# Graph attention with logarithms of edge counts added to the scores, and TensorE working in pairs of units

**Profile.** How to read it: one execution, slowest core, us unless ns; L and a number is a source line. 1 busy time by engine, 2 the same in 40 slices (tenths; PEclk the granted TensorE clock), 3 DMA queues, 4 the chain that set the end, 5 groups by cost and what they waited for, 6 DMA issues and landing times. The chain is left out here.

```text
span 4859.2 us, 99130 instructions
## 1 busy us (share of the span) xinstructions
PE 3569.0 (73%) x30228; PEld 2717.8 (56%) x30233; DVE 3241.7 (67%) x8172; ACT 1362.0 (28%) x2732; POOL 1016.7 (21%) x1062
## 2 busy tenths in 40 slices
PE   4777769663554554544559999889999799989996
PEld 2333358652444444444435555555555499968996
DVE  6998967675455555555437777557777677757776
ACT  2444434000111111111125655546555400010000
POOL 0000000003777777777700000000000000000000
PEclk8999979785555555555559999989999699978998
DMA  2343336442222222222211112022211211112110
GB/s 58 101 121 101 109 134 236 181 157 75 65 64 64 64 70 63 70 63 70 51 43 68 67 68 71 32 75 68 67 67 61 66 52 47 48 45 72 53 48 27
DMA packets 234284, 371.97 MB, mean 77 GB/s; under 512 B 167983, under 2 KB 177317, under 8 KB 234198
## 3 DMA queue, kind: packets, MB, share of 16 engines
q1 hardware_dynamic: 196438, 266.57, 17.1%
q0 software_dynamic: 34160, 83.88, 6.1%
q10 hardware_dynamic: 3600, 20.48, 1.0%
HBM read 270.92 MB, written 99.93 MB: 76 GB/s over the span
## 5 line engine op out<-in xcount | busy, mean ns | idle before, releaser
L1184 POOL DMA_INDIRECT en_got<-edge_q,en_now x928 | 919.9, 991 | 293.8 <-issue 271.7
L1384 PE MATMUL en_t<-ident,en_got 128*128 128x128 f32 x928 | 258.7, 434 | 678.2 <-DVE en_got L1276 678.1
L1384 PEld LDWEIGHTS en_t<-ident,en_got 128*128 128x128 f32 x928 | 166.1, 217 | 734.3 <-DVE en_got L1276 734.3
L467 PE MATMUL cnt_ps<-cnt_hot_l,cnt_hot_k 128*128 128x400 bf16 x1600 | 337.6, 350 | 148.0 <-DVE cnt_hot_l L430 132.0
L1977 PE MATMUL r0s_ps<-hp,r0s_bits 128*128 128x194 bf16 x5000 | 418.6, 247 | 10.3 <-DVE r0s_bits L1937 10.3
L1977 PEld LDWEIGHTS r0s_ps<-hp,r0s_bits 128*128 128x128 f16 x5000 | 418.1, 98 | 10.7 <-issue 10.4
L1977 PE MATMUL r1s_ps<-hp,r1s_bits 128*128 128x192 bf16 x5000 | 414.9, 246 | 10.3 <-DVE r1s_bits L1937 10.3
L1977 PEld LDWEIGHTS r1s_ps<-hp,r1s_bits 128*128 128x128 f16 x5000 | 414.4, 97 | 10.8 <-issue 10.5
L1392 PEld LDWEIGHTS en_o<-en_w2s,en_hid 128*128 128x128 f32 x1856 | 417.4, 333 | 0.0
L1392 PE MATMUL en_o<-en_w2s,en_hid 128*128 128x64 f32 x1856 | 413.5, 411 | 0.0
L1276 DVE TENSOR_TENSOR en_got<-en_got,p (+1 forms) x232 | 160.8, 693 | 359.7 <-ACTq L1428 323.1
(11 more groups left out here) (414 smaller groups left out, 6163.3 us busy)
## 6 DMA issues: line engine op xcount, KB each, us to landing
count_panels<-cnt_panel SPq DMA_DIRECT2D x25, 800.0 KB, 3.4
type_panels<-cnt_panel SPq DMA_DIRECT2D x25, 800.0 KB, 5.1
source_rows<-cnt_panel SPq DMA_DIRECT2D x25, 800.0 KB, 8.3
c0s_panel<-count_panels SPq DMA_DIRECT2D x25, 800.0 KB, 4.4
count_rows<-c0s_rows ACTq DMA_DIRECT2D x25, 800.0 KB, 3.4
c1s_panel<-count_panels SPq DMA_DIRECT2D x25, 800.0 KB, 6.3
c1s_rows<-count_rows SPq DMA_DIRECT2D x25, 800.0 KB, 8.0
a0s_no_row<-count_rows SPq DMA_DIRECT2D x25, 800.0 KB, 5.6
```

The source lines that it names most:

```text
L467: last = pe.matmul(ps[u][:, c * CUT:c * CUT + LO], halves[:, c, :], lows, start=fresh, stop=True, skip_group_check=True)
L1184: pool.indirect_dma_start(out=got[:, i, j, :], out_offset=None, in_=k.q[:, :], in_offset=bass.IndirectOffsetOnAxis(ap=now[i][:, j:j + 1], ...
L1384: last = pe.transpose(tps[i % 2][:, j * P:(j + 1) * P], got[:, i, j, :], k.ident[:, :])
```

**Starting point.**

- time, median of 2 runs: 4858.13 us (4854.02 to 4862.24)
- the profiled execution: its time, its span: 4860.89 us, 4859.2 us
- granted TensorE clock, mean of the span: 0.797
- first attention layer (a0s), transposes: 2538.6 to 3128.9 us of the span
- TensorE (PE) busy over the span: 3569.0 us (73%)
- VectorE (DVE) busy: 3241.7 us (67%)
- ScalarE (ACT) busy: 1362.0 us (28%)
- attention, VectorE `weigh` (L1752), 768-column form, per layer: 200 operations of all forms; 192.0 us
- attention, ScalarE `line` (L1622), per layer: 325 operations, 184.8 us

**Reference program.**

```python
def _transformer_conv(x, src, dst, wq, bq, wk, bk, wv, bv, ws, bs):   # H = 2 heads, C = 64
    q = (x @ wq + bq).reshape(n, H, C)
    k = (x @ wk + bk).reshape(n, H, C)
    v = (x @ wv + bv).reshape(n, H, C)
    alpha = jnp.einsum('ehc,ehc->eh', q[dst], k[src]) / jnp.sqrt(jnp.asarray(C, x.dtype))
    amax = jax.ops.segment_max(alpha, dst, num_segments=n)
    amax = jnp.where(jnp.isfinite(amax), amax, 0.0)
    ex = jnp.exp(alpha - amax[dst])
    denom = jax.ops.segment_sum(ex, dst, num_segments=n)
    a = ex / (denom[dst] + 1e-16)
    out = jax.ops.segment_sum(a[:, :, None] * v[src], dst, num_segments=n)
    return out.mean(axis=1) + x @ ws + bs

h = _transformer_conv(x, edge_index[0], edge_index[1], l1_wq, ...)
h = _transformer_conv(h, edge_index[0], edge_index[1], l2_wq, ...)
```

**Modification.**

`weigh` and the mask go. Since n * exp(s) = exp(s + ln n), the logarithm of the count is added to the score before the maximum, and the exponential's own accumulator gives the denominator. In the first layer ScalarE makes the logarithms (`log`, four quarters of 800 columns a window) and VectorE bends those of zero counts to a large negative number (`make`, four quarters); they are stored in HBM in f32, and the second layer loads them. `line` is shared: VectorE takes units 3, 7 and 12 in the first layer, and 1, 3, 5, 7, 9 and 12 in the second. TensorE does two `turn`s, then the two `sum_up`s of the pair before; the last `sum_up` of a window comes after the first two `turn`s of the next. The scores of the next window come in the first five pairs. The chunks of the exponential are 2, 4, 4 and 3 units, before 3, 4, 3 and 3. The copies in SBUF are doubled. Three parts of the kernel now load ScalarE's function tables by hand.

```diff
@@ count_edges and add_and_norm, ScalarE, at the start of the block
+            act.preload_act_table_set("sqrt_and_others")
@@ attention
-        CHUNK = [(0, 3), (3, 7), (7, 10), (10, NU)]
+        CHUNK = [(0, 2), (2, 6), (6, 10), (10, NU)]
+        by_v = [3, 7, 12] if first else [1, 3, 5, 7, 9, 12]
+        by_a = [j for j in range(NU) if j not in by_v]
-        ext = [sb(f"ext{u}", [P, 4 * P], F32) for u in range(2)]
+        ext = [[sb(f"ext{u}{t}", [P, 4 * P], F32) for t in range(2)] for u in range(2)]
+        PAIRS = [range(j, min(j + 2, NU)) for j in range(0, NU, 2)]
@@ ScalarE
+            act.preload_act_table_set("natural_log_exp_and_others")
-                    last = act.activation(seen[u][:, h, a:b], seen[u][:, h, a:b], ACT.Exp, bias=less[u][:, h:h + 1])
+                    last = act.activation(seen[u][:, h, a:b], seen[u][:, h, a:b], ACT.Exp, bias=less[u][:, h:h + 1],
+                                          accum_out=den[u][:, h, c:c + 1])
+            def log(w, u, i):
...
+                act.activation(logs[u][:, cols], rows[u][:, cols], ACT.Ln, bias=tiny[:, 0:1],
+                               scale=math.e).then_inc(logged, 1)
             def window(w, u, following):
...
+                for j in range(NU):
+                    if j == NU - 1 and not last_one:
+                        power(w + 1, 1 - u, 0)
+                    if j in by_a:
                         line(w, u, j)
+                    if j == 0 and not first_one:
+                        take_out(w - 1, 1 - u)
+                    if j in (0, 2, 6):
+                        power(w, u, (0, 2, 6).index(j) + 1)
+                    if first and following is not None and j in LOG_AT:
+                        log(w + 2, u, LOG_AT.index(j))
+            LOG_AT = [3, 4, 7, 8]
+            if first:
...
+                for w in range(2):
+                    for i in range(QUARTERS):
+                        log(w, w, i)
@@ TensorE
-            NEXT = {0: 2, 1: 3, 3: 4, 5: 5, 7: 6}
+            NEXT = {0: (0, 1), 1: (2, 3), 2: (4,), 3: (5,), 4: (6,)}
-                if more:
-                    score(w + 1, 1 - u, 0)
-                    score(w + 1, 1 - u, 1)
-                for j in range(NU):
-                    turn(w, u, j)
-                    if j >= 1:
-                        sum_up(w, u, j - 1)
...
-                sum_up(w, u, NU - 1)
+                for p, units in enumerate(PAIRS):
+                    for j in units:
+                        turn(w, u, j)
+                    if p == 0 and not first_one:
+                        sum_up(w - 1, 1 - u, NU - 1)
+                    for j in PAIRS[p - 1] if p else ():
+                        sum_up(w, u, j)
+                    if p == 1 and not first_one:
+                        turn_back(w - 1, 1 - u)
+                    for i in NEXT.get(p, ()) if not last_one else ():
+                        score(w + 1, 1 - u, i)
@@ VectorE
                     last = v.tensor_tensor_reduce(seen[u][:, h, c:c + wd], sps[(u + i) % 2][h][:, 0:wd],
-                                                  no_row[u][:, c:c + wd], 1.0, -3.0e38, ALU.subtract, ALU.max,
+                                                  logs[u][:, c:c + wd], 1.0, -3.0e38, ALU.add, ALU.max,
                                                   most[u][:, h, i:i + 1])
-            def weigh(w, u, c):
...
+            def make(w, u, i):
...
+                v.scalar_tensor_tensor(logs[u][:, cols], logs[u][:, cols], -NEG, logs[u][:, cols], ALU.mult,
+                                       ALU.min).then_inc(made, 1)
-            def mask(w, u):
...
+                if NU - 1 in by_v and not (isinstance(w, int) and w == 0):
+                    line(w - 1, 1 - u, NU - 1)
+                lines_to(1)
                 veils(0, 1)
-                weigh(w, u, 1)
+                lines_to(3)
                 veils(2)
                 if not (isinstance(w, int) and w == 0):
                     finish(w - 1, 1 - u, (w + 1) * TOP + (w - 1) * FINISH)
+                lines_to(5)
                 veils(3)
-                weigh(w, u, 2)
+                making(0)
+                lines_to(7)
                 veils(4)
-                weigh(w, u, 3)
+                making(1)
+                lines_to(9)
                 veils(5, 6)
                 if more:
                     own.at((w + 1) * TOP + w * FINISH)
                     find_top(w + 1, 1 - u)
-                if following is not None:
-                    mask(w + 2, u)
+                lines_to(NU)
+                making(2)
+                making(3)
```

More of the change, by code:

```diff
@@ L5 @@
 import itertools
+import math
 F32 = mybir.dt.float32
@@ L135, in allocate @@
     k.best = nc.dram_tensor("edge_best", [NP, D], F32).ap()
+    k.logs = nc.dram_tensor("count_logs", [W, P, NP], F32).ap()
     k.packed = nc.dram_tensor("type_panels", [W, P, W, P], U16).ap()
@@ L1513, in _, with attention @@
                 v.tensor_copy(k.kt[:, c:c + wd], qk[2 + s % 2][:, 0:wd]).then_inc(k_kept, 1)
-def attention(nc, k, name):
+def attention(nc, k, first, name):
     with ExitStack() as ctx:
@@ L1529, in attention @@
         NU = len(UNIT)
-        CHUNK = [(0, 3), (3, 7), (7, 10), (10, NU)]
+        CHUNK = [(0, 2), (2, 6), (6, 10), (10, NU)]
         NC = len(CHUNK)
         chunk_of = [c for c, (a, b) in enumerate(CHUNK) for _ in range(a, b)]
[L1534 to L1542, removed]
+        rows = [sb(f"rows{u}", [P, NP], BF16) for u in range(2)] if first else None
+        logs = [sb(f"logs{u}", [P, NP], F32) for u in range(2)]
+        tiny = sb("tiny", [P, 1], F32)
+        QUARTERS = 4
+        QUARTER = NP // QUARTERS
+        by_v = [3, 7, 12] if first else [1, 3, 5, 7, 9, 12]
+        by_a = [j for j in range(NU) if j not in by_v]
         seen = [sb(f"seen{u}", [P, 2, NP], F32) for u in range(2)]
@@ L1556, in attention, with free_for @@
         ops = [ctx.enter_context(nc.psum_tensor(f"{name}_o{u}", [P, CUT], F32)) for u in range(2)]
+        PAIRS = [range(j, min(j + 2, NU)) for j in range(0, NU, 2)]
+        def free_for(w, j):
+            return w * NU + (2 * (j // 2) if j >= 4 else 1 + j // 2)
         rows_in = [sem(f"rows_in{u}") for u in range(2)]
-        mask_in = [sem(f"mask_in{u}") for u in range(2)]
-        q_ok, masked, scored, veiled, top_ok, expd, weighed = map(
-            sem, ("q_ok", "masked", "scored", "veiled", "top_ok", "expd", "weighed"))
+        logs_in = [sem(f"logs_in{u}") for u in range(2)]
+        logs_out = [sem(f"logs_out{u}") for u in range(2)]
+        q_ok, scored, veiled, top_ok, expd = map(sem, ("q_ok", "scored", "veiled", "top_ok", "expd"))
+        tiny_ok, logged, made, lined_v = map(sem, ("tiny_ok", "logged", "made", "lined_v"))
         turned, lined, summed, outed, backed, done, own_v, passed_v, passed_p, passed_e = map(
@@ L1575, in _, with load, again, keep @@
         def _(sp):
[L1576 to L1584, removed]
+            def load(w, u):
+                if first:
+                    sp.dma_start(rows[u][:, :], k.at[ds(w, 1), :, :].rearrange("w p n -> p (w n)")
+                                 ).then_inc(rows_in[u], 16)
+                else:
+                    sp.dma_start(logs[u][:, :], k.logs[ds(w, 1), :, :].rearrange("w p n -> p (w n)")
+                                 ).then_inc(logs_in[u], 16)
+            def again(w, u):
+                if first:
+                    sp.wait_ge(logged, (w - 1) * QUARTERS)
+                else:
+                    sp.wait_ge(veiled, (w - 1) * NS + 2)
+                load(w, u)
+            def keep(w, u):
+                sp.wait_ge(made, (w + 1) * QUARTERS)
+                sp.dma_start(k.logs[ds(w, 1), :, :].rearrange("w p n -> p (w n)"), logs[u][:, :]
+                             ).then_inc(logs_out[u], 16)
             for w in range(2):
-                load(w, w, no_row, mask_in)
-                load(w, w, rows, rows_in)
+                load(w, w)
             with sp.Fori(2, W - 1, 2) as w:
-                both(w, 0)
-                both(w + 1, 1)
-            both(W - 1, 0)
+                for u in range(2):
+                    again(w + u, u)
+                    if first:
+                        keep(w - 2 + u, u)
+            again(W - 1, 0)
+            if first:
+                for w in range(W - 3, W):
+                    keep(w, w % 2)
+                sp.wait_ge(logs_out[0], 16 * (W // 2 + 1))
+                sp.wait_ge(logs_out[1], 16 * (W // 2))
         @block.gpsimd
         def _(pool):
+            pool.memset(tiny[:, :], 2.0 ** -60).then_inc(tiny_ok, 1)
             def ready(w, u):
@@ L1620, in line @@
                 act.wait_ge(turned, w * NU + j + 1)
-                act.wait_ge(summed, w * NU + j + 1)
-                act.activation(ext[(u + j) % 2][:, 0:2 * n * P], tps[slot(j)][:, 0:2 * n * P],
+                act.wait_ge(summed, free_for(w, j))
+                act.activation(ext[(u + j // 2) % 2][j % 2][:, 0:2 * n * P], tps[j % 2][:, 0:2 * n * P],
```

(106 more changed lines are left out.)

4 lines of the change are left out of this document (2 added, 2 removed).

**Forecast.** The prediction took TensorE to bound both attention layers. From 4858 us it took 65 for the windows, added 9 for the openings and took 5 for table loads: 4797 us, range 4758 to 4832.

**Effect.** Faster: a run takes 2.8% less time than it did.

| | before | after |
|---|---|---|
| time, median of 2 runs | 4858.13 us | 4722.73 us (4720.87 to 4724.59) |
| the profiled execution: its time, its span | 4860.89, 4859.2 us | 4724.59, 4722.9 us |
| TensorE busy over the span | 3569.0 us | 3469.7 us |
| VectorE busy | 3241.7 us | 3048.5 us |
| ScalarE busy | 1362.0 us | 1373.4 us |

The ratio is 0.9721, interval 0.9704 to 0.9738: 135 us less. The two layers between their first and last transposes give 52.3 + 74.5 = 127 of it. Of these, 94 us are busy time of TensorE, although it computes the same products, and 32.5 us are idle time. Another 9.7 us are gained ahead of the first transposes of the two layers (2.7 and 7.0).

What follows compares the result with a forecast made beforehand.

Steps and rivals of the forecast that it cites:

- TensorE's own work stays the same: Both attention layers: TensorE works 21.7 us a window before and after, so only idle time, at most 112 us, can be saved.
- the wait for ScalarE's last copy: Last products of each window: about 1.7 us of TensorE idling, to be filled with the next window's transposes.
- The new wait of 0.8 us for the second chunk of the exponential: Window start: ScalarE is done 4.3 us after the first transpose, TensorE has 3.6 us of work, so it idles 0.8.
- VectorE's saved multiplication: Attention layers: taking the multiplication by the counts off VectorE gives almost nothing of itself, as VectorE isn't the limit.
- Openings of 6 and 3 us: Layer starts: logarithms and fixes cost the first layer some 6 us more than the masks; an f32 load costs the second 3.
- The table loads: Loading ScalarE's function tables earlier may return about 5 us, an estimate without a row.
- The slower outcome: Logarithms, accumulator reads and copies crowd ScalarE and VectorE to 24.5 us a window, 4895 us; slower by over 2%: 0.03.
- 65 us had been forecast from waits: Both layers: about 22.6 us a window instead of 23.9, so 1.3 us saved in each of 50 windows.

**Why the prediction was wrong.**

The forecast was 4797 us, at most 4832 and at least 4758; the kernel took 4722.73.

**The step that failed: "TensorE's own work stays the same, so 21.7 us is the floor, and 50 windows could give back at most 112 us".** The products stay the same, but the busy time held the cost of changing the array between shapes. A run of four transposes took 0.59 us from start to start, one of eight 1.02, which is 0.44 us of work for four and 0.15 us for the change. The changed kernel has 20 runs of one shape a window where there were 31, ten of the eleven fewer by working in pairs, and 11 x 0.147 us x 50 windows is 81 us. In the traces TensorE's working time a window fell from 21.75 to 20.0 us in one layer and 19.75 in the other, (1.75 + 2.0) x 25 = 94 us, and over the whole layers its busy time fell by the same 94; the 13 us that the count leaves were not taken apart. A hint was in the trace of the kernel before: a score slice took 1.06 us alone, and two in a row 1.92, 0.20 less than twice that.

**This is the main cause of the measured outcome, and it was shown.** With the pairs split again, transposes and products alternating at the same lag and with waits that differ by 2 us in all, the kernel took 4792.3 us, 70 more. With products that use all 128 columns, so that they have the transposes' shape, the same split cost nothing (4914.53 against 4924.73 us) and four transposes took 0.44 us. With TensorE's whole order put back the kernel took 4816.19 us, so that the order holds 94 of the 135 us, and TensorE's idle time was the same to 0.1 us. The Trainium skill, "TensorEngine Tiling (Array Packing)", Key Properties, says that changing the tiling mode, and not just the tile, drains TensorE. The traces agree, at 0.15 us a change: the cost goes when the shapes are made equal.

**A second step that failed: that the wait for ScalarE's last copy, about 1.7 us a window, goes because the next window's transposes stand there.** TensorE waited 1.60 us at that place before, and waits 0.96 in the first layer and 0.27 in the second. The transposes put there do not fill the wait, because they wait for the same copy: unit 12 and the next window's unit 0 share a PSUM buffer in the changed kernel. With the last products back in their own window and the pairs kept, the kernel took 4727.07 us, 4 more by the medians and 12 by the ratios, whose intervals overlap, and the two layers took 1056.2 us against 1055.6. With TensorE's whole order put back, it still idled 32 us less over the two layers than in the kernel before. So the gain in waits comes from elsewhere. By the trace before, the copies stood behind the next window's first exponential on ScalarE (1.76 us), and in the changed kernel VectorE makes the last one. That sharing holds a part: with all copies on ScalarE, in TensorE's old order, the kernel took 4839.44 us, 23 us more by the medians and 27 by the ratios, with TensorE idle 12.8 us longer and the granted clock down to 0.97 in the second layer. Where the other 20 us of shorter waits come from was not shown.

**The new wait of 0.8 us for the second chunk of the exponential: right.** It is 0.81 us in the windows shown of both layers. From a window's first transposes to its third unit's it takes 4.15 us (4.3 forecast), and TensorE's work there fills 3.35 (3.6 forecast). A second new wait was missed: in the first layer the copy of the last unit stands behind 1.89 us of work on the logarithms on VectorE, and TensorE waits 0.96 us; in the second layer it waits 0.27 at that place, for the exponential.

**That VectorE's saved multiplication brings almost nothing of itself: not tested alone.** With TensorE's order put back, the logarithms, the shared copies, the places of the scores and the table loads together bring 42 us.

**Openings of 6 and 3 us: missed, and small.** From the start of the attention block to the first masked score it was 9.2 us and is 12.7 in the first layer, 3.5 more. In the second it was 10.8 and is 6.8, as the kernel before had put the second window's mask, and the wait for its load, ahead of the first score. Net, nothing. The first window's time from there to its first transposes fell by another 2.7 and 3.1 us. The table loads were put at 5 us, without a row; the attention starts 3.3 us earlier (2510.79 against 2514.12), and no run shows what of that the loads are. In all, 9.7 us were gained ahead of the first transposes, where a loss of 4 was forecast.

**The slower outcome, engines crowded to 24.5 us a window: did not come.** The windows take 21.8 and 20.8 us, 24.0 before.

**The sum.** The terms gave 61 us and the kernel 135. Left out were 94 us of TensorE's busy time, most of it shape changes; against it 65 us had been forecast from waits, which gave 32.5, the difference mostly since the first layer's new wait on VectorE was not seen; and the openings gave 9.7 instead of costing 4. The figures of the forecast do not quite close: 4.3 less 3.6 is 0.7 and not 0.8, and 21.7 + 0.8 is 22.5 and not 22.6, which would make 70 to 75 us of the 65. It also let the 0.5 us of idling a window that is not the wait for the last copy go without a reason; the pieces that made it up (0.28, 0.20 and 0.18 us in the window read before) did go.

**What to carry to other kernels.**

Count on TensorE the changes between runs of different array shapes (the R*C figure in the rows), and take the step of a run at two lengths from the trace: what is left over is paid at each change, and is counted as busy, so a TensorE at 90% busy can still have time to give. Here it was 0.15 us at 0.44 us of work, a quarter of the time, and working in pairs, with the copies' buffers doubled, was most of what cut the runs from 31 to 20 a window. Where an engine is the bound, its busy time is not a floor until that has been taken apart; and before hiding the wait for a copy behind other work, look at what stands ahead of that copy in its engine's order, and whether the other work needs the buffer that the copy frees. Here it did, and the move brought nothing that could be measured.

**What the runs showed of the hardware.**

- A change between 128*128 and 128*64 costs TensorE 0.15 us at full clock; between a transpose and a float32 product of one shape no cost is seen (0.44 us for four transposes either way).
- Two float32 products of half the array's columns, one for each half, take half the time of two of full width (0.44 against 0.89 us for a unit's four). The Trainium skill, "TensorEngine Tiling (Array Packing)", Key Properties, says that different tiles work in parallel; these rows agree.
- After some 1.9 us of idling in three pieces at a window's start (0.91, 0.44 and 0.57), the granted clock fell to its lower level for a few us in 16 windows of the kernel in which ScalarE makes all copies. That is no rule: the same three pieces left it at 1.00 in three earlier windows of that kernel, and in most windows that had them where VectorE shares the copies and all else is the same. The kernel before idled 1.60 us in one piece there, with 0.3 us more in every second window, and the clock fell in 3 of its windows.
